# An attention and mixture-of-experts block on one core: reordered early work, earlier first tile loads, paced copies

### What is the reference?

```python
v = _log_map(mu, x)                       # clip, sum of squares, roots, a logarithm per token
q = proj_h(v @ Wq.T); k = proj_h(v @ Wk.T)   # 16 heads of 8; first component sqrt(1 + sum of squares)
sc = (-q0 * k0 + sum of the other components) / dh ** 0.5
at = softmax(sc); out = at @ vv
attention = _project(_exp_map(mu, out @ Wo.T))
# experts: softmax over 8 experts, top 2, silu(x Wg) * (x Wu) down by Wd, weighted sum
```

### What was edited?

- The second token half of batch 0: the transposes of its keys go from the middle of step 2 to the end of step 1, their picks from the middle of step 3 to the end of step 2, the transposes of its queries from step 4 to step 5. On DVE the queries' sums move behind the read of the keys (step 2) and their root is due from step 3, with half of batch 2's statistics taken in step 1. POOL waits for the queries' first components (the fourth `timed`) before it squares batch 1.
- Rank goes from step 19 to step 18, which puts output transpose 1 from step 18 into step 19; the estimate `room` is 1.2 us smaller in every eighth step, counts late reads, and the choice is always ended in the step before rank. On DVE two operations of the choice so come behind the copy of sums in step 17, and the last part of the variance root behind that in step 9.
- Output transpose 2 goes from step 26 to the end of step 29, behind the logarithm, and one `warm` matmul comes ahead of the scores of step 30.
- On SP, the wait for the scatter and the load of the first tile come in step 60 instead of behind step 64, the loads of tiles 1 and 2 in step 62, after the stack half of that step.
- ScalarE gets a square root of one column behind its last exponential; nobody reads its result.

```diff
--- before.py
+++ after.py
@@ -66,7 +66,9 @@
 for n in range(2, NG):
     STACK_AT.update({(n, 2): GSTEPS * (n - 1)} if n % GB else {(n, 0): GSTEPS * (n - 1), (n, 1): GSTEPS * (n - 1) + 14})
 STACK_LOADS = sorted(STACK_AT, key=lambda v: STACK_AT[v])
-RANK_AT = 19
+RANK_AT = 18
+
+LOG_AT = 28
 
 MID, LATE = 0, 1
 
@@ -77,14 +79,18 @@
     u += [(HEAD, 0, "qkv", (1, 0)), (HEAD, 0, "qkv", (1, 1)), (HEAD, 0, "logits", (0, 0))]
     u += [(HEAD, 0, "qkT", (0, 1)), (HEAD, 0, "qkT", (0, 0)), (HEAD, 0, "qkv", (1, 2)), (HEAD, 0, "qkv", (1, 3))]
     u += [(HEAD, 0, "st", (0, 1, 0)), (HEAD, 0, "st", (0, 0, 0)), (HEAD, 0, "logits", (0, 1))]
-    u += [(RANK_AT, MID, "rank", ())]
+
+    u += [(1, LATE, "qkT", (1, 1)), (2, LATE, "st", (0, 1, 1)), (RANK_AT, MID, "rank", ())]
     u += [(x, MID, "x", (k,)) for k, x in enumerate(X_AT)] + [(y, MID, "y", (k,)) for k, y in enumerate(Y_AT)]
 
 
 
 
-    chains = [[(JT * c + (12 if FFN0 < JT * c + 12 < Y_AT[-1] else 10), "o", (c,)) for c in range(2 * NG - 1)]]
-    chains += [[(2, "qkT", (1, 1)), (3, "st", (0, 1, 1)), (4, "qkT", (1, 0)), (7, "st", (0, 0, 1))]]
+    chains = [[(JT * c + (12 if FFN0 < JT * c + 12 < Y_AT[-1] else 10), "o", (c,)) for c in range(2 * NG - 1)
+               if c != LOG_AT // JT - 1]]
+
+    u += [(LOG_AT + 1, LATE, "o", (LOG_AT // JT - 1,))]
+    chains += [[(5, "qkT", (1, 0)), (7, "st", (0, 0, 1))]]
     chains += [[(at, "xT", (b, 0)), (at + 1, "logits", (b, 0)), (at + 1, "xT", (b, 1)), (at + 2, "logits", (b, 1))]
                for b, at in ((1, 5), (2, 11), (3, 13))]
     for hb in range(2, NHB):
@@ -363,14 +369,15 @@
                     if STACK_AT[load] == st:
                         load_stack(*load)
 
-            for st in range(FFN0 - 1):
+            for st in range(NSTEP):
                 stacks(st)
-            sp.wait_ge(s["experts_ready"], 1)
-            sp.wait_ge(s["scattered"], 16 * TOP * NT)
-            for f in range(TB):
-                load_tile(f)
-            for st in range(FFN0 - 1, NSTEP):
-                stacks(st)
+                if st == FFN0 - 6:
+                    sp.wait_ge(s["experts_ready"], 1)
+                    sp.wait_ge(s["scattered"], 16 * TOP * NT)
+                    load_tile(0)
+                if st == FFN0 - 4:
+                    load_tile(1)
+                    load_tile(2)
                 if st in Y_AT and Y_AT.index(st) + TB < FT:
                     f = Y_AT.index(st)
                     sp.wait_ge(s["lent_read"], PLACE["y", (f,)] + 1)
@@ -452,6 +459,7 @@
             pool.wait_ge(s["ss_ready"], 1)
             pool.wait_ge(s["timed"], 3)
             normalise(1)
+            pool.wait_ge(s["timed"], 4)
             square_v(1)
             pool.wait_ge(s["nmr_ready"], 3)
             normalise(2)
@@ -620,13 +628,15 @@
                     act.wait_ge(s["gu_psum"], n + 1)
                     A(th[0:m, n % 2, :], bank(GU_BANK + n % 2)[0:m, 0:ST], ACT.Tanh, scale=0.5
                       ).then_inc(s["tanh_done"], 1)
-                if st == 28:
+                if st == LOG_AT:
                     act.wait_ge(s["log_ready"], 1)
                     A(number("ln", JT, NT), number("a", JT, NT), ACT.Ln).then_inc(s["ln_ready"], 1)
                 if st == 24:
                     act.wait_ge(s["mask_ready"], 2)
                     A(tiny["em"][:], tiny["dm"][:], ACT.Exp).then_inc(s["exp_dm"], 1)
 
+
+            A(spare[:, 0:1], number("sd", 0, 1), ACT.Sqrt)
             t0, t1, t2 = NT - JT, NT - HJ, NT
             e3, w3 = esq[:, :, 1:], wproj[:, (B - 1) % 2, :, 1:]
             act.wait_ge(s["last_clip"], 1)
@@ -1104,11 +1114,16 @@
 
             def early():
 
+                stats_2 = token_stats(2)
                 for w in (1, 0):
-                    at, us = ((1, 0.8), (-1, 0.3))[w]
+                    at, us = ((3, 0.8), (-1, 0.3))[w]
+                    if w == 0:
+                        for _ in range(2):
+                            yield 1, 0.5
+                            next(stats_2)
+                        yield 2, 0.6
+                        sums_of(1, 0)
                     yield at, us
-                    if w == 0:
-                        sums_of(1, 0)
                     dve.wait_ge(s["qkss_ready"], 4 - w)
                     for _ in dve_root_parts(lambda ins: ins.then_inc(s["q0_ready"], 1), norms_of(1, w), norms_of(1, w),
                                             1.0 + EPS):
@@ -1122,7 +1137,7 @@
                         means_of_rows(1, 2)
                 for b in (2, 3):
                     yield 0, 0.4
-                    for _ in token_stats(b):
+                    for _ in stats_2 if b == 2 else token_stats(b):
                         yield 0, 0.5
                 yield 0, 0.8
                 dve.wait_ge(s["mv_ready"], B)
@@ -1218,8 +1233,14 @@
                 slices -= reads(st, MID)
                 if st < FFN0:
                     kinds = [USES[i][2] for i in USES_AT.get((st, MID), ())]
-                    room = min(room, 0.5) + max(1.9, 1.5 + sum(turn[k] for k in kinds)) - sum(length[k] for k in kinds)
-                    while first_at <= st and (room > 0.3 or first_at < 0):
+                    late = [USES[i][2] for i in USES_AT.get((st - 1, LATE), ())]
+                    room = min(room, 0.5) + max(1.9, 1.5 + sum(turn[k] for k in kinds + late))
+                    room -= sum(length[k] for k in kinds + late)
+
+                    if st and st % JT == 0:
+                        room -= 1.2
+
+                    while first_at <= st and (room > 0.3 or first_at < 0 or first_at < RANK_AT == st + 1):
                         room -= first_us
                         first_at, first_us = next(first_work, (NSTEP, 0.0))
                 else:
@@ -1429,6 +1450,10 @@
             for i in USES_AT[HEAD, 0]:
                 write(i)
             for st in range(NSTEP):
+                if st == LOG_AT + 2:
+                    free = USES_AT[st + 1, MID][0]
+                    pe.wait_ge(s["lent_read"], BANK_FREE[free])
+                    warm(1, LENT_BANKS[free])
                 scores(st, 0)
                 scores(st, 1)
                 if st == 0:
```

### Where does the old version spend its time?

The page is one execution under the profiler, slowest core; times in us unless marked ns, Lnnn a source line. Parts: engine busy times, 40 slices in busy tenths (PEclk is TensorE's granted clock), DMA queues, the critical chain, the costliest instruction groups (busy, mean ns, idle before and its releaser), DMA issues.

```text
span 729.2 us, 13241 instructions
## 1 busy us (share of the span) xinstructions
PE 676.2 (93%) x4826; PEld 311.8 (43%) x4826; DVE 444.4 (61%) x1235; ACT 548.3 (75%) x676; POOL 276.1 (38%) x544
## 2 busy tenths in 40 slices
PE   4889889999699999999999999998999999999993
PEld 2434222323155554544555555544455555532231
DVE  7875624452157685866675768676666575832656
ACT  5657797988588786857777788675677788789982
POOL 2116777776002624533512172354361217340000
PEclk9989998999899999999999999999999999999998
DMA  4348113163702224153272142324318224116100
GB/s 130 116 153 305 58 34 109 49 195 116 251 1 92 104 88 145 49 167 115 90 248 91 42 144 95 110 82 161 118 57 276 77 64 141 43 59 260 58 1 29
DMA packets 34703, 82.48 MB, mean 113 GB/s; under 512 B 5932, under 2 KB 11187, under 8 KB 34640
## 3 DMA queue, kind: packets, MB, share of 16 engines
q1 hardware_dynamic: 29520, 72.67, 30.1%
q0 software_dynamic: 4544, 8.44, 3.5%
q10 hardware_dynamic: 576, 0.53, 0.2%
HBM read 49.16 MB, written 33.36 MB: 113 GB/s over the span
## 4 chain that ended last, share of the span: by engine, by line
PE 74%; ACT 9%; DVE 8%; POOL 3%; issue 2%; DMA 2%; SPq 1%; POOLq 0%; DVEq 0%
PE ps L1397 27%; PE ps L1386 15%; PE ps L1415 13%; ACT ex L611 8%; PE ps L1359 7%; PE ps L1295 6%; PE ps L1334 3%; PE ps L1372 1%; PE ps L1321 1%; POOL rtmp_pool L262 1%; DVE qkT L759 1%; DVE qkT L757 1%; DMA xs_s<-expert_in 1%; PE ps L1421 1%; DMA parts<-qkT 1%
## 5 line engine op out<-in xcount | busy, mean ns | idle before, releaser
L611 ACT ACTIVATE ex<-ps 128x1024 f32<-128x1024 f32 x512 | 493.6, 1022 | 154.1 <-PE ps L1386 150.7
L1397 PE MATMUL ps<-ex,vaug 128*9 128x512 f32 x2048 | 273.9, 607 | 2.6 <-DVE osb L1066 1.7
L1386 PE MATMUL ps<-qst,kst 32*128 32x512 f32 x1024 | 168.2, 503 | 12.7 <-ACT ex L611 10.7
L1386 PEld LDWEIGHTS ps<-qst,kst 32*128 32x128 f32 x1024 | 67.6, 184 | 244.7 <-ACT ex L611 230.0
L495 POOL DMA_INDIRECT expert_out<-ys_s,y_at x78 | 81.4, 1044 | 186.0 <-DVE ys_s L777 168.7
L1415 PE MATMUL ps<-xs_hi,w_hi 128*128 128x256 f32 (+1 forms) x234 | 77.1, 329 | 1.6 <-DVE hT L1084 1.6
L475 POOL DMA_INDIRECT expert_in<-xn_rows,slot x64 | 62.7, 979 | 19.7 <-issue 19.5
L1415 PE MATMUL ps<-xs_hi,w_lo 128*128 128x256 f32 (+1 forms) x234 | 65.9, 281 | 0.0
L1415 PE MATMUL ps<-xs_lo,w_hi 128*128 128x256 f32 (+1 forms) x234 | 65.8, 281 | 0.0
L1359 PE MATMUL ps<-w_ex,hT 128*128 128x128 f32 (+1 forms) x468 | 62.6, 283 | 0.0
L1081 DVE SCALAR_TENSOR_TENSOR ga<-th,ps 128x256 f32<-128x256 f32 (+1 forms) x117 | 48.4, 413 | 18.2 <-ACT th L621 17.9
(11 more groups left out here) (229 smaller groups left out, 611.5 us busy)
## 6 DMA issues: line engine op xcount, KB each, us to landing
w_ex<-wpack SPq DMA_DIRECT2D x39, 544.0 KB, 3.6
parts<-qkT SPq DMA_DIRECT2D x64, 256.0 KB
kst<-parts SPq DMA_DIRECT2D x12, 512.0 KB, 5.3
qst<-parts SPq DMA_DIRECT2D x12, 512.0 KB, 6.4
xs_s<-expert_in SPq DMA_DIRECT2D x39, 129.0 KB, 3.8
expert_in<-w_ex SPq DMA_DIRECT2D x9, 512.0 KB, 9.1
xn_rows<-expert_out SPq DMA_DIRECT2D x4, 512.0 KB, 6.9
v_all<-expert_out SPq DMA_DIRECT2D x4, 512.0 KB, 7.7
```

The costliest lines, as they stand in the source:

```text
L611: A(ex[:, st % 2, 2 * hp:2 * hp + 2, :], ps[:, 2 * hp:2 * hp + 2, :], ACT.Exp, scale=DH ** -0.5, bias=SHIFT).then_inc(s["exp_done"], 1)
L1386: last = M(ps[:, h, :], kst[n % 2][rows, kb * P:(kb + 1) * P], qst[n % 2][rows, qh * QH:(qh + 1) * QH], start=True, stop=True)
L1397: last = M(bank(O_BANK)[32 * h:32 * h + VA, :], vaug[:, n // GB % 2, kb, at:at + VA], ex[:, st % 2, h, :], start=(kb == 0), stop=(kb == JT ...
```

### What were the times without the change?

| | |
|---|---|
| median of three runs | 731.3 us (729.76 to 732.84) |
| the profiled execution's own time | 730.97 us |
| its span, from first to last instruction | 729.2 us |
| its mean granted TensorE clock | 0.974 |
| TensorE, ScalarE, DVE, POOL busy | 93%, 75%, 61%, 38% of the span |

### What did the forecast say?

TensorE, busy 93% of the span, was taken as the bound. Gains of 11.7 at the first tile (including 8.0 from the loop), 1.15 and 0.4 sum to 13.25, giving 718.0 us by the median; range 715.0 to 723.5.

### Faster or slower?

The edit saved 1.6% of the run time.

The changed kernel takes **720.92 us** at the median of four executions (717.51 to 721.22), against 731.95 before on the same chip: ratio 0.9842, 95% interval 0.9825 to 0.986. In a second set of runs it takes 719.83 (five executions, 719.31 to 722.54) against 731.42: 0.9857, interval 0.9839 to 0.9874. So it is faster, by 11 to 12 us instead of the 13.25 forecast; the time lies in the range, 2 to 3 us over the forecast of 718.0. The nine executions lie between 717.51 and 722.54, with their median at 720.68.

A forecast was written before the change was run, and what follows sets the result against it.

The forecast's parts named there:

- The likeliest case: The forecast itself, chance 0.50: 718.0 us, with the clock kept high and a 0.8 us wait for the first tile.
- the four places: Steps 2 to 4, 17, 29 and 66, where TensorE lost time; low clock at any would show the forecast wrong.
- Rival 2: Clock still falls at steps 17 and 30; loop gains 4.7, tile not late: 720.5 us, chance 0.12.
- rival 1: Step 66: scatter lands 4.1 us after its issue, so the first tile stays late: 721.2 us, chance 0.19.
- A: Steps 1 to 15: reordered early work brings step 8 4.4 us earlier; 3.5 is left from step 11 on.
- The 0.9 that was to be given back: Steps 8 to 16: batch 2's transposes wait 0.9 us for POOL's later second normalisation.
- B: Steps 16 to 19: weighing's wait falls from 1.72 to 0.8 us and the clock is kept: 2.0 us.
- C: Steps 26 to 32: moved transposes and a filler leave 0.7 us idle behind the logarithm: 2.5 us gained.
- D: Step 66: first tile there at 184.3 instead of 196.03, 11.7 us; 1.15 more from the low clock behind it.
- E: The tail: the 1.28 us table load moves into ScalarE's earlier idle time: 0.4 us gained.

The follow-up runs named there:

- early_undone: Changed kernel with the upper keys turned at step 2, the queries' root ahead of them, batch 2's statistics later, no added POOL wait: 722.9 us, ratio 0.988.
- tiles_alone: Kernel before with only SP's part of the change (first tile loaded at step 60, next two at step 62): 724.54 us, ratio 0.9894.
- tiles_undone: Changed kernel with SP's part as before, the first three tiles loaded at step 65 again: 727.6 us, ratio 0.994.
- fill_all: Changed kernel with filler matmuls on TensorE both in the head and at steps 17 and 30: 719.09 us, ratio 0.9827.
- fill_17_30: Changed kernel with a filler ahead of step 17's weighing and a second one behind step 29: 720.16 us, ratio 0.9841.
- logits_fill: The kernel of logits_late with fillers in the head and at steps 17 and 30 added: 718.02 us, ratio 0.9832.
- logits_late: Changed kernel with the second half of the first batch's logits moved from the head's end to step 3's end: 721.89 us, ratio 0.9882.

### Why was the prediction right, and where it was not?

**Direction** and the causes of the waits held: every wait that the diff aims at shrank, and the time is faster, in the range. The likeliest case was not the one that came, and by the prediction's own list the low clock at two of the four places is a sign that it was wrong. **Rival 2 came**, the clock falling at steps 17 and 30: it gave 720.5 with a loop 4.7 us sooner; the loop came 4.0 and 5.5 us sooner in the two profiles, with 721.22 and 719.31. Much of rival 1 came with it, the late landing of the scatter. The two misses did not add up, since the late tile met a late loop: TensorE reached it at 187.56 instead of 183.5, the tokens landed at 187.63 instead of 184.2. That the time is within 3 us of the forecast owes something to that, and to where the clock happened to fall in an execution.

**A (3.5).** In the second profile, with the clock in the head as before (0.99), more came than forecast: step 8 at 49.82 instead of 50.8, the scatter 5.1 us sooner instead of 3.5. early_undone gives back 3.4 to 3.8 of it, the forecast's size. It takes 1.5 us less for steps 0 to 8 than the kernel before (23.90 against 25.44), 1.3 of them in steps 4 to 7, at a clock of 0.97 instead of 0.85. The 0.9 that was to be given back between steps 8 and 16 came as 0.25. In the first profile, with the low clock in the head and steps 0 to 3, A brought less: 2.1 at step 8 and 1.9 at the scatter, of which 1.3 are lost before step 0, in code that the diff leaves alone (in tiles_alone, whose head and early part are those of before, step 0 comes at 32.26). There "I take the clock as high" is the step that failed. The wait before batch 2's transposes came (0.55 us on the normalisation, 0.9 forecast). POOL's new wait held one square until 43.60, and the next normalisation, at 56.51, then waited 11.03 us for something else: it cost nothing, as said; a kernel that lacks that wait alone was not run.

**B and C (2.0 and 2.5).** The waits were sized about right (0.82 for 0.8, 0.95 for 0.7). The clock, which B takes "as kept with half the idle time" and C counts as high, fell in both profiles: that is the step that failed. It left 0.9 of B, and 1.2 of C in the first profile. In the second it left 0.4 of C and stayed low into step 32, so that steps 32 to 35 took 10.59 us instead of 9.72: C brought nothing there. With the clock held by fillers the forecast sizes appear: steps 16 to 19 take 2.02 us less than before (11.76 to 9.74), steps 28 to 31 1.84 less (12.99 to 11.15), with 0.4 in steps 24 to 27.

**D (11.7 + 1.15).** SP's order was the cause, as tiles_alone and tiles_undone show, and step 66 lost 5.7 of its 8.15 us, as the wait of 4.50 and the 1.15 say. The tile came at 187.63 and not at 184.2, mostly by two terms: the scatter started 1.6 later than forecast, and it landed 3.57 behind the end of its last issue, where 2.1 was taken; the first rival's 4.1 is nearer, and in the second profile it came (4.2, by SP's release). The likely reason is the loop again. The eight stores move with it, so that a loop only 4.0 instead of 8.0 us sooner left them beside the scatter's end. SP's eight stores and the scatter's landing in fill_all (first two), in the changed kernel and in early_undone:

```profile
168.99 6.17 SPq L333 DMA_DIRECT2D parts<-qkT  x8
...
177.75 2.98 DMA expert_in<-xn_rows,slot
```

```profile
171.78 7.22 SPq L333 DMA_DIRECT2D parts<-qkT  x8
```

```profile
174.11 7.36 SPq L333 DMA_DIRECT2D parts<-qkT  x8
...
179.06 5.66 DMA expert_in<-xn_rows,slot
```

Stores issued by 175.2, well before the last scatter: 2.98 us from its issue, or 2.0 from the issue's end, the forecast's 2.1. Issued until 179.0, beside it: 4.54 [the chain above]. Issued until 181.5: 5.66. In the eleven profiles where SP waits for the whole scatter at step 60 with nothing of the tile loaded yet, it is released 2.0 to 2.3 us behind the end of the last issue in the three kernels whose last store was issued over 2 us before that (fill_17_30, fill_all, logits_fill), and 3.2 to 4.9 in the other eight. No run moves the stores alone, so this is an order seen in all of them and not a test. The rule of the Trainium skill (DMA: Bandwidth & Descriptors, section Queues, rings and completion order), that the DMA engines take turns between queues with work, agrees with this order. The token load took 3.62 for 3.8, and no wait for the stack half appeared at step 68.

**E (0.4).** The table load stands at 702.51, behind the last exponentials, and the second root's two operations are 0.43 apart instead of 0.90:

```profile
702.51 1.28 ACT L639 ACT_TABLE_LOAD   x1
...
710.12 0.17 DVE L1292 TENSOR_SCALAR c_q<-c_ss 128x4 f32<-128x4 f32 x1
...
710.55 0.17 DVE L310 TENSOR_SCALAR c_z<-c_sd 128x4 f32<-128x4 f32 x1 [0.20 <-ACT c_sd L651]
```

0.47 won, about the forecast; no run has this part alone. By the 2.66 us that the Trainium skill (ScalarE: Activation LUTs, section What ACT_TABLE_LOAD costs) gives for a switch, an estimate of 1.8 would have gone; the trace does not bear that out.

What stays open is why the clock falls in the head of one execution and not of the next. The fillers in the head and the moved logits did not decide it. Nor is it known why the clock stayed high at step 17 in the one profile of logits_late.

### What carries over to other kernels?

Where the trace of before shows the clock low behind a wait, shortening the wait is not enough to count the clock as won; the sum should carry both prices, and a filler in what is left of the wait is a cheap test of whether it can be held. When a wait is taken from a loop, follow the transfers that the loop issues: here they moved with it, and how far decided what another queue's scatter had to share. And profile a kernel more than once before a term of one or two us is read from one trace.

### What did the runs show of the hardware?

An idle time of TensorE of 0.82 us was followed by the low clock in six of seven profiles, and one of 0.94 or 0.95 us in seven of seven; with 0.91 and 0.86 us of filler work in their place the clock stayed at 1.00 in four of four. An idle time of 0.97 us in the head of the kernel before was not followed by it (0.99 from 20 us to step 0). The same head's products took 1.54 or 2.77 us in two executions of one kernel. A token load of 129 KB landed in 2.04 us when issued without its weights and in about 3.6 right behind them, while the scatter's landing beside those weights grew from 2.98 to 5.04.
